# Weights on ScalarE's DMA queue, and every second token tile normalised by VectorE

## The edit

SyncE issues only the four token loads ahead of the small net's weights. ScalarE issues, before anything else, the constants, the two halves of the value weights and the weights of heads 0 and 1, on its own queue. In each pair of token tiles the even one is normalised by ScalarE as before, the odd one by VectorE at the end of its step N. TensorE's order changes in its first line: `Z12` becomes `Z3` ahead of T2 and T3 and `Z8` behind them, and T4 and T5 come ahead of a0 and a1.

```diff
 FRONT = {
-    "tensor": """Z9 T0 T1 Z12 T2 T3 B0 B1 a0 a1 T4 T5 B2 B3 b0 b1 T6 T7 V2 ...
+    "tensor": """Z9 T0 T1 Z3 T2 T3 Z8 B0 B1 T4 T5 a0 a1 B2 B3 b0 b1 T6 T7 V2 ...
...
 # sync_program
-    image(0)
-    sp.dma_start(M["consts"][:, :], dram["consts"]).then_inc(S["consts_in"], 16)
-    sp.dma_start(M["raw_wv"][:, 2:4, :], dram["wv"][:, 2:4, :]).then_inc(S["wv_in0"], 16)
-    image(1)
-    sp.dma_start(M["raw_wv"][:, 0:2, :], dram["wv"][:, 0:2, :]).then_inc(S["wv_in1"], 16)
-    head_weights(0)
-    image(2)
-    head_weights(1)
-    image(3)
+    for j in range(CT):
+        image(j)
...
 # tensor_program
+    def normalised(s):
+
+        pe.wait_ge(S["f_norm_v" if s % 2 else "f_norm"], s // 2 + 1)
...
             if n >= HALF:
-                pe.wait_ge(S["f_norm"], n - HALF + 1)
+                normalised(n - HALF)
...
         elif kind == "B":
-            pe.wait_ge(S["f_norm"], n + 1)
+            normalised(n)
...
             if n < 2:
                 pe.wait_ge(S["f_lo"], HALF * (n + 1))
-                pe.wait_ge(S["f_norm"], 7 + n)
+                normalised(6 + n)
...
 # scalar_program
+    act.dma_start(M["consts"][:, :], dram["consts"]).then_inc(S["consts_in"], 16)
+    act.dma_start(M["raw_wv"][:, 2:4, :], dram["wv"][:, 2:4, :]).then_inc(S["wv_in0"], 16)
+    act.dma_start(M["raw_wv"][:, 0:2, :], dram["wv"][:, 0:2, :]).then_inc(S["wv_in1"], 16)
+    for h in range(2):
+        act.dma_start(M[f"raw_q{h}"][:, :, :].rearrange("p k n -> p (k n)"), dram["wqk"][h])\
+           .then_inc(S["wqk1_in" if h else "wqk_in"], 16)
     act.preload_act_table_set("natural_log_exp_and_others")
...
         elif kind == "N":
             act.wait_ge(S["f_var"], VAR_STEPS * (n + 1))
-            for s in (2 * n, 2 * n + 1):
-                act.activation(XT[s][:, :], token_bank(B, s)[:, :], ACT.Identity, bias=M["f_nb"][:, s:s + 1],
-                               scale=M["f_r"][:, s:s + 1]).then_inc(S["f_norm"], 1)
+            s = 2 * n
+            act.activation(XT[s][:, :], token_bank(B, s)[:, :], ACT.Identity, bias=M["f_nb"][:, s:s + 1],
+                           scale=M["f_r"][:, s:s + 1]).then_inc(S["f_norm"], 1)
...
 # vector_program, step N
             normalise("f", slice(2 * n, 2 * n + 2), VAR_STEPS * n, S["f_var"], S["f_root"], 2 * n + 2)
+            s = 2 * n + 1
+            dve.wait_ge(S["f_var"], VAR_STEPS * (n + 1))
+            dve.tensor_scalar(M["XT"][s][:, :], token_bank(B, s)[:, :], M["f_r"][:, s:s + 1], M["f_nb"][:, s:s + 1],
+                              ALU.mult, ALU.add).then_inc(S["f_norm_v"], 1)
```

More of the change, by code:

```diff
@@ L47 @@
     "warm", "hi_v", "hi_v0", "lo_v", "w_scale", "w_hi", "w_lo", "hi_o", "lo_o", "bq", "hi_f", "ffn",
-    "f_tok", "f_stat", "f_aggr", "f_var", "f_root", "f_norm", "f_back", "f_hi", "f_lo", "f_v", "f_vhi", "f_vlo",
+    "f_tok", "f_stat", "f_aggr", "f_var", "f_root", "f_norm", "f_norm_v", "f_back", "f_hi", "f_lo", "f_v", "f_vhi", "f_vlo",
     "f_qk", "f_qk_hi", "f_qk_lo", "f_kdup0", "f_kdup1",
@@ L201, in _ @@
             def _(act):
-                scalar_program(act, schedule("scalar"), S, M, B)
+                scalar_program(act, schedule("scalar"), S, dram, M, B)
             @block.vector
@@ L221 @@
 FRONT = {
-    "tensor": """Z9 T0 T1 Z12 T2 T3 B0 B1 a0 a1 T4 T5 B2 B3 b0 b1 T6 T7 V2 B4 B5 V3 B6 B7 Q0 V4 Q1 Q2 V5 Q3 P0 P1 V6
+    "tensor": """Z9 T0 T1 Z3 T2 T3 Z8 B0 B1 T4 T5 a0 a1 B2 B3 b0 b1 T6 T7 V2 B4 B5 V3 B6 B7 Q0 V4 Q1 Q2 V5 Q3 P0 P1 V6
         A0 t0 V7 A1 t1 A2 t2""",
@@ L354, in head_weights @@
     def head_weights(h):
[L356 to L360, removed]
+        sp.wait_ge(S["w_lo"], h if h > 2 else 1)
+        sp.dma_start(M["raw_q0"][:, :, :].rearrange("p k n -> p (k n)"), dram["wqk"][h]).then_inc(S["wqk_in"], 16)
     def duplicate_keys(h):
@@ L855, in tensor_program, with scalar_program @@
             mm.then_inc(S["b_back"], 1)
-def scalar_program(act, order, S, M, B):
+def scalar_program(act, order, S, dram, M, B):
     XT, XH, OT, OHL, VS, QS, KHL, PR, PH, OB, QK = (M[k] for k in (
```

## The program it belongs to

```
xs = layer_norm_over_channels(x)                    # 8 images, 512 channels, 32 x 32 = 1024 tokens
q, k, v = xs @ Wq.T + bq, xs @ Wk.T + bk, xs @ Wv.T + bv      # 8 heads of 64
attn = softmax(q @ k.T / sqrt(64))
x = x + reshape((attn @ v) @ Wo.T + bo)
t = tokens of x
t = t + ffn(layer_norm(t))                          # a small three-layer net on a few columns
```

## The kernel as it stood

| | |
|---|---|
| time, median of 3 runs | 338.86 us (338.48 to 356.04) |
| time of the profiled execution | 335.88 us |
| its span, slowest core | 334.1 us |
| spans of the 8 cores | 331.1 to 334.1 us |
| TensorE busy | 319.3 us (96%) |
| VectorE busy | 256.3 us (77%) |
| ScalarE busy | 221.2 us (66%) |
| GpSimd busy | 132.8 us (40%) |
| chain that ended last, shares | TensorE 80%, VectorE 10%, ScalarE 5%, DMA 2% |

### One profiled run, no edit

The page is one execution under the profiler, slowest core; times in us unless marked ns, Lnnn a source line. Parts: engine busy times, 40 slices in busy tenths (PEclk is TensorE's granted clock), DMA queues, the critical chain, the costliest instruction groups (busy, mean ns, idle before and its releaser), DMA issues.

```text
span 334.1 us, 4914 instructions; the slowest of 8 cores (331.1 to 334.1 us)
## 1 busy us (share of the span) xinstructions
PE 319.3 (96%) x1695; PEld 258.8 (77%) x1695; DVE 256.3 (77%) x508; ACT 221.2 (66%) x407; POOL 132.8 (40%) x129
## 2 busy tenths in 40 slices
PE   6899999999999999999999999989999999999993
PEld 5687888787878788888888888868788877757582
DVE  1688658978787778878878788898979798879552
ACT  1466436868677786876878768896666575456632
POOL 0323116243743552654554534574654343331200
PEclk9899999999999999999999999999999999999998
DMA  6920043003303224411410434358000000000006
GB/s 158 325 88 31 0 96 95 0 2 94 94 33 94 44 62 119 96 31 35 113 42 1 96 94 126 96 125 224 1 0 2 0 2 0 0 3 0 32 31 190
DMA packets 12313, 22.37 MB, mean 67 GB/s; under 512 B 1280, under 2 KB 3456, under 8 KB 12160
## 3 DMA queue, kind: packets, MB, share of 16 engines
q1 hardware_dynamic: 12288, 22.05, 25.1%
HBM read 9.46 MB, written 2.10 MB: 35 GB/s over the span
## 4 chain that ended last, share of the span: by engine, by line
PE 80%; DVE 10%; ACT 5%; DMA 2%; issue 2%; SPq 0%; ACTq 0%
PE pT L587 14%; PE pJ L559 9%; PE pO L603 8%; PE pO L604 8%; PE pS L577 8%; PE pS L576 8%; PE pJ L637 6%; PE pv L779 4%; PE pq L559 2%; DVE PL L1084 2%; DMA consts<-in_consts 2%; PE pv L730 1%; DVE OT L1068 1%; DVE OT L1067 1%; ACT OB L880 1%
## 5 line engine op out<-in xcount | busy, mean ns | idle before, releaser
L457 POOL TENSOR_SCALAR PR<-PR,rinv 128x1024 f32<-128x1024 f32 x64 | 72.0, 1125 | 113.5 <-DVE rinv L1058 113.5
L1084 DVE TENSOR_TENSOR PL<-pT,PH 128x512 fp32r<-128x512 f32 x128 | 82.2, 684 | 24.0 <-ACT PH L902 23.3
L902 ACT ACTIVATE PH<-pT 128x512 fp32r<-128x512 f32 x128 | 69.6, 596 | 42.2 <-PE pT L587 41.9
L1054 DVE TENSOR_REDUCE nmax<-pS 128x1 f32<-128x1024 f32 x64 | 78.0, 1218 | 11.8 <-PE pS L577 11.4
L871 ACT ACTIVATE PR<-pS,nmax 128x1024 f32<-128x1024 f32 x64 | 71.5, 1118 | 1.6 <-DVE nmax L1054 1.2
L587 PE MATMUL pT<-consts,PR 128*128 128x128 f32 x512 | 67.3, 274 | 2.7 <-DVE PL L1084 2.4
L587 PEld LDWEIGHTS pT<-consts,PR 128*128 128x128 f32 x512 | 58.8, 141 | 13.7 <-issue 4.8
L576 PE MATMUL pS<-KHL,QS 128*128 128x512 f32 x128 | 50.5, 395 | 0.2 <-ACT PR L871 0.2
L577 PE MATMUL pS<-KHL,QS 128*128 128x512 f32 x128 | 50.3, 393 | 0.0
L603 PE MATMUL pO<-PH,VS 128*128 128x512 f32 x120 | 48.7, 406 | 0.5 <-DVE OT L1068 0.5
L604 PE MATMUL pO<-PL,VS 128*128 128x512 f32 x120 | 47.3, 394 | 0.0
(11 more groups left out here) (208 smaller groups left out, 450.1 us busy)
## 6 DMA issues: line engine op xcount, KB each, us to landing
KHL<-HL SPq DMA_DIRECT2D x22, 256.0 KB, 3.6
QS<-HL SPq DMA_DIRECT2D x22, 128.0 KB, 3.0
X<-in_x_tokens SPq DMA_DIRECT2D x4, 512.0 KB, 9.6
raw_q<-in_wqk SPq DMA_DIRECT2D x8, 256.0 KB, 3.6
raw_wv<-in_wv SPq DMA_DIRECT2D x2, 512.0 KB, 8.2
KHL<-KHL SPq DMA_DIRECT2D x2, 512.0 KB, 4.3
raw_image<-in_wo SPq DMA_DIRECT2D x1, 1024.0 KB, 6.5
X<-in_x SPq DMA_DIRECT2D x2, 512.0 KB, 7.6
```

The source lines that it names most:

```text
L457: pool.tensor_scalar(PR[g % 2][:, :], PR[g % 2][:, :], M["rinv"][:, g:g + 1], 1.0, ALU.mult, ALU.mult)\
L902: act.activation(PH[ck % 2][:, 4 * half:4 * half + 4, (g % 4) * P:(g % 4 + 1) * P], pT[half][:, :].rearrange("p (k n) -> p k n", k=4), ACT ...
L1054: dve.tensor_reduce(nmax[:, g:g + 1], pS[g % 2][:, :], AX.X, ALU.max, negate=True).then_inc(S["a_max"], 1)
L1084: dve.tensor_tensor(PL[ck % 2][:, ks, qs], pT[half][:, :].rearrange("p (k n) -> p k n", k=4), f32(PH[ck % 2][:, ks, qs]), ALU.subtract).th ...
```

## Measured

The kernel now needs 1.7% more time.

The kernel became slower: 344.37 us (median of 6 runs, 342.57 to 345.15) against 338.35 us, a ratio of 1.0166 with a 95% interval of 1.0138 to 1.0193. That is 5.6 us by the ratio, on the other side of the forecast and outside its range. The ratios here are estimated from fast runs alone (one run of before, at 356.04 us, was a slow one), so they are not the quotients of the medians. In the profiled executions the spans of the cores lay between 331.1 and 334.1 us before and between 339.0 and 342.7 us after. The profiled execution of before was a quick one (335.88 us), so the two traces lie somewhat further apart than the times.

What follows compares the result with a forecast made beforehand. Bound by TensorE, its front by the load and by normalising tiles 0 and 1: 0.3 + 0.34 + 0.81 + 0.34 = 1.8 us won, about 0.7 taken back, about 1.1 gained; 337.8 us, range 336.0 to 339.7.

Steps and rivals of the forecast that it cites:

- a second queue brings no bandwidth: Load front: by 6.53 us the one queue has also moved part of the value weights, so a second adds no bandwidth.
- the second and third token loads: Load front: with the second queue, the second and third token tiles land one or two microseconds earlier.
- The fillers: Front before B0: one filler less, at a mean 0.34 us; fillers, not normalising, release B0, so it starts about 0.3 us earlier.
- The first token tile: Load front: the first token tile lands as before, give or take half a microsecond.
- The way to a slower end that the prediction named: Front: value weights beside the first tokens hold tile 0 back a microsecond, VectorE's added work opens an equal gap; 340.0 us.
- The sum: After 12 us: TensorE's idle 0.34, 0.81 and 0.34 us can be won, against about 0.7 us taken back by VectorE.
- 0.7 us given back to VectorE: Front, VectorE: four more tiles of about 0.7 us delay the low halves TensorE reads; about 0.7 us lost.
- The gaps on ScalarE's copy: After 12 us: TensorE's 0.34 us idle on ScalarE's copy, which T4 and T5 ahead of a0 can fill if tokens are there.
- the weights' cast: After 12 us: TensorE's 0.81 us idle on VectorE's cast of the value weights, which T4 and T5 can also fill.
- the one ahead of B6: After 12 us: TensorE's 0.34 us idle on ScalarE's normalising of tile 6 and 7, taken away by the split normalising.

## Review

### Why the prediction was wrong

**The main cause.** The second queue held back the tokens of tiles 2 and 3, and with them T2 and all that follows. It did not add bandwidth: by 11 us the one queue had moved 2.10 to 2.32 MB on the eight cores, the two together 2.04 to 2.47 MB. It changed who got it. On the slowest core, between 6.14 and 12.7 us, SyncE's queue with the tokens moved 480 packets and 0.49 MB, ScalarE's queue with the weights 410 packets and 1.10 MB: the weights have rows of 4 and 2 KB, the tokens of 1 KB. T2 started 3.5 us later (14.45 against 10.94 us, median of the cores). With the loads put back on one queue, and all else of the change kept, T2 started at 10.51 us and the kernel took 339.70 us instead of 344.37, a ratio to before of 1.0042 instead of 1.0166. With SyncE's later loads held until these tokens had landed, T2 still started at 13.60 us (one run), so about 2.7 of the 3.5 us are the weights'. That the length of the rows decides it is in part argued: about 2.5 us is an estimate from the bytes moved. With the value weights in rows of 1 KB the queues moved 0.91 and 0.90 MB in the same stretch and T2 started at 9.37 us, but there the weights also began to move later.

**The step that failed.** The prediction said that a second queue brings no bandwidth, and that the second and third token loads come one or two microseconds earlier. The first half held. The second was given no reason, and it set nothing against it for the weights that are now served beside these loads: T2, which waits for the second load, started 3.5 us later. The Trainium skill, "DMA: Bandwidth & Descriptors", section "Issuing engines are not separate DMA queues", says that DMAs from different issuing engines run on the same DMA engines and interleave; the two queues put into the kernel before, with nothing else changed, agree: 340.94 us, 0.74% slower.

**The fillers.** The prediction let B0, the first transpose back, start 0.3 us earlier, since one filler less runs and the fillers, not the normalising, release B0. It read this on the slowest core. On the other seven, T2 had waited 0.51 to 2.21 us for its tokens, so there the load set the start of B0 even before the change. Moreover, eight fillers now stood behind T2 and T3, so when those came late the fillers came after the wait. B0 started 7.5 us later in the median core (19.33 against 11.87 us): 3.5 us is T2's delay, and from T2 to B0 it took 4.9 us instead of 0.9. With the eight moved ahead of T2 again, and the two queues kept, B0 started at 15.91 us and the kernel took 341.51 us, a ratio of 1.0100 instead of 1.0166: 2.2 us. The low clock added a part: after 7.46 us of idle time, T2 and T3 took 1.97 us at a granted clock of 0.50, where 1.09 us at 1.00 was the usual time before. From T2 to B0 the slowest core needed 4.65 us; with the value weights in rows of 1 KB the same steps took 2.68 us, at a granted clock of 1.00. By these two, about 2 us are the clock's, as an estimate.

**The first token tile.** It was to land as before, give or take half a microsecond. In the one profiled execution of each, its load landed 4.9 us after the issue in the median core, before 4.05, so this step missed by a little. T0 started only 0.33 us later (5.69 against 5.36 us), as on half of the cores it had waited for the constants before. The way to a slower end that the prediction named, tile 0 held back by a microsecond, had the right mechanism but the wrong tile and a third of the size: it was T2, for tiles 2 and 3, that started 3.5 us later.

**Behind B0.** The sum was 0.34 + 0.81 + 0.34 us of idle time won and 0.7 us given back to VectorE, 0.8 us net. The median stretch from B0 to the first attention product became 0.65 us shorter (35.22 against 35.87 us). That the size is near is luck, as its parts were not right: the waits in this stretch add up to 1.71 us before and 1.69 us after in the median core. The gaps on ScalarE's copy and on the weights' cast are gone, the one ahead of B6 stayed at 0.27 to 0.31 us on all cores, and VectorE's new wait is 1.4 us, not 0.7. Where the 0.65 us come from was not traced. The stretch also rests on tokens that come early enough for T4: with one queue in the old order and the fillers ahead, T4 waited 0.36 to 3.78 us for its tokens, and the stretch was 37.24 us. So the rest of the change, without the queues, was 0.29% slower than before, not faster.

**What adds up.** The fillers' 2.2 us and the queues' price overlap: the queues cost 2.5 us in the kernel before, 4.2 us in the changed kernel with its fillers behind T3. The remainder, 1.0 to 1.4 us, is what the rest of the change costs with one queue (339.56 us with the fillers ahead of T2, 339.70 us behind T3). How it divides between the order of TensorE and the normalising on VectorE was not tried.

### What to carry to other kernels

A second issuing queue is no second road: before moving loads to it, ask which load the first compute waits for, and compare the rows that each load is made of, because a load in long rows beside one in short rows got the larger share here (1.10 against 0.49 MB). On one queue, the order of issue can hold the weights behind the tokens that are wanted first: T2 started at 10.51 us with one queue, at 14.45 us with two. Work that only fills a wait belongs ahead of the instruction that waits. Behind it, it is paid when nothing else would have made the engine wait: 2.2 us with two queues, nothing clear of noise with one, where the next tokens were awaited anyway. And which wait ends last is to be read on every core: the slowest core was the only one of eight on which the fillers, and not the load, set T2.

### What the runs showed of the hardware

Two DMA queues with work moved about equally many packets, whatever their size. Between 6.14 and 12.7 us, on the slowest core of each run, ScalarE's and SyncE's queue moved 410 and 480 packets in the changed kernel (4 and 2 KB beside 1 KB), 458 and 463 with the later tokens held back, 908 and 907 with the value weights in packets of 1 KB. With all weights in packets of 1 KB and eight loads, issued late by ScalarE, it was 682 and 929. Where ScalarE's queue was nearly through by 12.7 us, as on core 3 of the changed kernel (705 of its 720 packets), the counts part (443 and 806). A load did not land when its bytes would have been through in order: by the landing of the second tokens SyncE's queue had moved 1.71 MB, though the first two token loads are only 1.05 MB. Why later loads of a queue get so far ahead was not tried. Eight loads of weights in 1 KB rows took 8.1 us of ScalarE's time to issue (4.60 + 3.52), four in longer rows 2.9 us (0.45 + 0.45 + 1.95). The size of the rows alone does not explain it: the value weights in 1 KB rows took 1.3 us in two issues (0.62 + 0.64), 4.60 us in four.
